# One expert product in four moves from VectorE to GpSimd in a mixture-of-experts kernel

## The chip, the cores and the metric

The kernel runs on one core of one Trainium2 chip. A core has five engines with queues of their own: TensorE (PE in the profile; its weight loads are PEld), VectorE (DVE), ScalarE (ACT), GpSimd (POOL) and SyncE (SP), which issues most of the transfers here. They meet only at semaphores. SBUF is the working memory that all engines read; PSUM holds eight banks of 128 x 512 floats, into which PE writes and which here ACT and DVE read. The metric is the device time of one execution in microseconds (us).

## The reference, cut to what matters

A self-attention over 8 images (256 tokens of 64 channels), a second attention, and then a mixture of experts, all in float32:

```python
probs = softmax(x @ gate_w + gate_b)                 # 16 experts
top_probs, top_idx = top_k(probs, 2)                 # two experts count for a token
dispatch = sum(one_hot(top_idx) * normalised(top_probs))
h1 = einsum('bsd,edh->bseh', x, w1)                  # but every expert is computed
h2 = einsum('bsd,edh->bseh', x, w2)
hidden = silu(h1) * h2
expert_out = einsum('bseh,eho->bseo', hidden, w3)
t = t + einsum('bseo,bse->bso', expert_out, dispatch)
```

The "gated product" is `silu(h1) * h2`.

## The kernel before, in words

The tokens are cut into four blocks of 512 (two images each). Each engine has its own program, and all engines walk the same loops: `attention` (the two attentions of all blocks, first 56 us), then `experts`, which runs n = 0 to 63, that is 4 blocks x 16 experts. Inside `experts` a table named `BESIDE` puts what is left of the attention and of the routing of later blocks ahead of certain n; a number such as z(3) below is step "z" of block 3.

For expert n, PE writes h1 into one of two banks (`h1_bank`) and h2 into one of two (`h2_bank`), each with two matmuls (`w_hi`, `w_lo`). ACT makes `sil = silu(h1)` (L511). DVE multiplies it with the bank of h2 into `hid` (L726; `hid` lies in the tile `probs`, so the profile writes probs<-sil,bank). The product frees the bank of h2 for expert n + 2, and h2's matmuls wait for it.

Two experts make a pair. `pair_out` on PE multiplies both `hid` by w3 into an `o_bank`; DVE weighs the bank with the routing weights `dd` into `xo` (L747), and POOL adds `xo` to `acc` (L429). `due` says after which n a pair is made: PE makes two pairs after n = 7, 11, 15 and so on, those of the four experts before the last four, and nearer at the very end (pairs 28 and 29 after n = 61, pairs 30 and 31 right after n = 63). POOL's program has no addition for the last two pairs of the last block; PE folds those `xo` and `acc` into the output bank (`finish`), DVE adds the residual (L754), SP stores.

The routing of a block runs beside the experts: on DVE the steps "top", "gap" and "route" (L686 to L718, small instructions on SBUF tiles), on POOL one small power (L422), then "rows": PE transposes `disp` (L896), ACT copies it to `dT` (L502), SP writes it to memory and reads it back, spread over partitions, as `dd` (L366, L377). The first `dd` must have landed before DVE can weigh pair 0, and DVE's program has that weighing ahead of the product of expert 8. Layer norms of later blocks ("bn2" to "z", L645 to L665 on DVE, a power on POOL, L418) run there too; z is what PE transposes in step "zT" (L874).

The order on each engine is the order in which the program is written. The lines around the change, on DVE and on POOL:

```python
dve.wait_ge(sil_ok, nth(b, e)); dve.wait_ge(h2_ready, nth(b, e))
nc.vector.tensor_tensor(hid[:, e % HIDS, :], sil[:, e % 2, :], h2_bank[e % 2][:], ALU.mult).then_inc(hid_ok, 1)
...
pool.wait_ge(xo_ok, pth(b, p))
nc.gpsimd.tensor_tensor(acc[:, b % 2], acc[:, b % 2], xo[:, p % 2, :], ALU.add).then_inc(acc_ok, 1)
```

Of the kernel before, what the change touches and what calls it, by code (L numbers as in the profile page):

```python
# [6 lines left out]
F32 = mybir.dt.float32  # L7
# [3 lines left out]
ALU = mybir.AluOpType  # L11
ACT = mybir.ActivationFunctionType
# [7 lines left out]
def conv_attn_moe_kernel(nc, x, Wf, bf, Wg, bg, Wh, bh, Wo, bo, gamma, gate_w, gate_b, w1, w2, w3, out):  # L20
# [11 lines left out]
    E = w1.shape[0]  # L32
    H = w1.shape[2]
# [8 lines left out]
    HIDS = LATE + 4  # L42
# [15 lines left out]
    with ExitStack() as ctx:  # L58
        def sb(name, shape, dt=F32):
            return ctx.enter_context(nc.sbuf_tensor(name, shape, dt))  # L60
# [4 lines left out]
        def sem(name):  # L65
            return ctx.enter_context(nc.semaphore(name))
# [28 lines left out]
        hi = sb("hi", [P, BLOCKS, N], F32R)  # L95
# [30 lines left out]

        sil = sb("sil", [P, 2, N])
        hid = probs.rearrange("p b i m n -> p (b i) (m n)")
        xo = sb("xo", [P, 2, N])
        acc = sb("acc", [P, 2, N])  # L130
        t3 = sb("t3", [P, 2, T, C])
# [3 lines left out]
        h1_bank, h2_bank, o_bank, fold_bank, dT_bank = bank[0:2], bank[2:4], bank[4:6], bank[6], bank[7]  # L135
# [38 lines left out]
        ctx_ready = sem("ctx_ready")  # L174
# [40 lines left out]
        h1_ready = sem("h1_ready")  # L215
        h2_ready = sem("h2_ready")
        sil_ok = sem("sil_ok")
        hid_ok = sem("hid_ok")

        o_ready = sem("o_ready")  # L220
        xo_ok = sem("xo_ok")
# [15 lines left out]
        def tiles(b):  # L237
            return slice(b * T, (b + 1) * T)
# [4 lines left out]
        def nth(b, e):  # L243

            return b * E + e + 1

        def pth(b, p):

            return b * PAIRS + p + 1

        def ath(b, p):

            return b * (PAIRS - 1) + p
# [41 lines left out]
        def attention(attend):  # L295
            for groups, steps in SECTIONS:
                for blocks in groups:
                    for step in steps:
                        for b in blocks:
                            attend(b, step)  # L300
            for b, steps in SECOND:
                for step in steps:
                    attend(b, step)

        def experts(attend, expert, pair, finish, apart=0):

            last = BLOCKS * E
            made = 0

            def due(k):  # L310

                late = min(LATE, 2 * (last // 4 - 1 - k // 2))
                return 4 * (k // 2) + 3 + late + apart * (k % 2)

            for n in range(last):
                for b, steps in BESIDE.get(n, []):
                    for step in steps:
                        attend(b, step)
                expert(n // E, n % E)
                while made < last // 2 and n >= due(made):  # L320
                    pair(made // PAIRS, made % PAIRS)
                    made += 1
                k = n - (E - 1) - LATE - 1 - FOLD_LATE
                if k >= 0 and k % E == 0:
                    finish(k // E)
            for k in range(made, last // 2):
                pair(k // PAIRS, k % PAIRS)
            finish(BLOCKS - 1)
# [57 lines left out]
        @block.gpsimd  # L386
        def _(pool):

            nc.gpsimd.memset(ident[:], 0.0).then_inc(pool_step, 1)
            nc.gpsimd.memset(fold[:], 0.0).then_inc(pool_step, 1)  # L390
            nc.gpsimd.iota(iota_i[:], pattern=[[1, E]], base=0, channel_multiplier=0).then_inc(pool_step, 1)
            nc.gpsimd.memset(pow_half[:], -0.5).then_inc(pool_step, 1)
            nc.gpsimd.memset(euler[:], math.e).then_inc(pool_step, 1)
            pool.wait_ge(pool_step, 5)
            nc.gpsimd.affine_select(out=ident[:], in_=ident[:], compare_op=ALU.not_equal, fill=1.0, base=0,
                                    pattern=[[-1, P]], channel_multiplier=1).then_inc(ident_ok, 1)
            nc.gpsimd.affine_select(out=fold[:], in_=fold[:], compare_op=ALU.not_equal, fill=1.0, base=0,
                                    pattern=[[-1, C]], channel_multiplier=1).then_inc(pool_step, 1)
            pool.wait_ge(pool_step, 6)
            nc.gpsimd.affine_select(out=fold[:], in_=fold[:], compare_op=ALU.not_equal, fill=1.0, base=-HALF,  # L400
                                    pattern=[[-1, C]], channel_multiplier=1).then_inc(ident_ok, 1)
            nc.gpsimd.tensor_copy(iota_e[:], iota_i[:]).then_inc(ident_ok, 1)

            def attend(b, step):
                if step == "s":

                    es = slice(4 * b, 4 * b + 4)
                    pool.wait_ge(w12_hi_ok, b + 1)
                    nc.gpsimd.tensor_tensor(w12_lo[:, es, :], w12[:, es, :], w12_hi[:, es, :].bitcast(F32),  # L409
                                            ALU.subtract).then_inc(w12_ok, 1)  # L410
                if step == "eps1":

                    pool.wait_ge(var1_ok, b + 1)
                    nc.gpsimd.tensor_tensor(rstd[:, b], var_eps[:, b], pow_half[:], ALU.pow).then_inc(rstd1_ok, 1)  # L414
                if step == "eps2":

                    pool.wait_ge(var2_ok, b + 1)
                    nc.gpsimd.tensor_tensor(rstd[:, b], var_eps[:, b], pow_half[:], ALU.pow).then_inc(rstd2_ok, 1)  # L418
                if step == "gap":

                    pool.wait_ge(gap_ok, b + 1)
                    nc.gpsimd.tensor_tensor(e2[:, tiles(b)], euler[:], gap[:, tiles(b)], ALU.pow).then_inc(e2_ok, 1)  # L422

            def add_pair(b, p):

                pool.wait_ge(xo_ok, pth(b, p))
                if p > 1:
                    pool.wait_ge(acc_ok, ath(b, p - 1))
                nc.gpsimd.tensor_tensor(acc[:, b % 2], acc[:, b % 2], xo[:, p % 2, :], ALU.add).then_inc(acc_ok, 1)  # L429

            def pair(b, p):

                if p >= 1 and not (b == BLOCKS - 1 and p >= PAIRS - 2):
                    add_pair(b, p)

            attention(attend)
            experts(attend, lambda b, e: None, pair, lambda b: None)

        @block.scalar
        def _(act):  # L440
# [64 lines left out]

            def expert(b, e):
                act.wait_ge(h1_ready, nth(b, e))

                if nth(b, e) > 2:
                    act.wait_ge(hid_ok, nth(b, e - 2))  # L510
                nc.scalar.activation(sil[:, e % 2, :], h1_bank[e % 2][:], ACT.Silu).then_inc(sil_ok, 1)  # L511

            experts(attend, expert, lambda b, p: None, lambda b: None)

# [1 line left out]
        def _(dve):  # L516
# [201 lines left out]
                    nc.vector.tensor_tensor(disp[:, ts], disp[:, ts], hot[:, 1, ts], ALU.add).then_inc(disp_ok, 1)  # L718

            def hidden(b, e):  # L720
                dve.wait_ge(sil_ok, nth(b, e))
                dve.wait_ge(h2_ready, nth(b, e))

                if nth(b, e) > HIDS:
                    dve.wait_ge(o_ready, pth(b, (e - HIDS) // 2))
                nc.vector.tensor_tensor(hid[:, e % HIDS, :], sil[:, e % 2, :], h2_bank[e % 2][:],  # L726
                                        ALU.mult).then_inc(hid_ok, 1)

            def weigh(b, p):
# [31 lines left out]
        def _(pe):  # L761
            def mm(out_, lhsT, rhs, start, stop):
                return nc.tensor.matmul(out_, lhsT, rhs, start=start, stop=stop)  # L763
# [135 lines left out]
            def pair_out(b, p):  # L899


                if (b, p) == (0, 0):
                    pe.wait_ge(ctx_ok, BLOCKS - 1)
                    pe.wait_ge(w3_in, 16)
                if (b, p) == (0, 1):
                    pe.wait_ge(lg_ok, 1)
                if pth(b, p) > 2:
                    pe.wait_ge(xo_ok, pth(b, p - 2))
                for k in range(2):
                    e = 2 * p + k  # L910
                    pe.wait_ge(hid_ok, nth(b, e))
                    last = mm(o_bank[p % 2][HALF * k:HALF * k + HALF, :], w3_sb[:, e, :], hid[:, e % HIDS, :],
                              True, True)
                last.then_inc(o_ready, 1)

            def expert(b, e):
                if e == 0:
                    pe.wait_ge(zs_ok, b + 1)
                for dst, c0, ready, freed in ((h1_bank, 0, h1_ready, sil_ok), (h2_bank, H, h2_ready, hid_ok)):

                    if nth(b, e) > 2:
                        pe.wait_ge(freed, nth(b, e - 2))
                    mm(dst[e % 2][:], w12_hi[:, e, c0:c0 + H], zs[:, b, :], True, False)
                    mm(dst[e % 2][:], w12_lo[:, e, c0:c0 + H], zs[:, b, :], False, True).then_inc(ready, 1)

# [50 lines left out]
```

## Time and profile before

| | |
|---|---|
| three runs | 177.18, 178.47, 181.75 us; median 178.47 us |
| the profiled execution | 178.46 us, of which the span from first to last instruction is 176.6 us |
| busy time in the span | PE 153.6, DVE 127.5, ACT 74.3, POOL 57.8 us |
| mean granted clock of TensorE | 0.961 of full speed |
| the chain that ended last | PE 67%, DVE 20%, DMA 5%, issue 3%, POOL 3% |

The profile is of one execution. "Busy" counts the time in which an engine runs instructions; the chain that ended last is followed back from the last instruction to whatever released each step. A wait is put down to the engine whose signal came last. Times in the rows are microseconds from the start of the span.

### The profile page before, as it was taken

The numbers are of one execution on the slowest core, as the hardware profiler recorded it, in microseconds if no ns is written. First come the engines' busy times: TensorE is split into PE (matmuls) and PEld (weight loads), VectorE is DVE, ScalarE is ACT, GpSimd is POOL, SyncE is SP. The second block draws the span as 40 slices with busy tenths as digits, with TensorE's granted clock in tenths as the row PEclk, the third lists the DMA queues.
The fourth block names the chain that finished last, engine by engine and source line by source line (L and its number), as shares of the span: only waits on it lengthen the run. The fifth ranks groups of instructions, "written<-read, shape, count | busy, mean of one in ns | idle before, by whom it ended". The sixth has DMA issues, their size and how long they took to land.

```text
span 176.6 us, 2499 instructions
## 1 busy us (share of the span) xinstructions
PE 153.6 (87%) x796; PEld 102.7 (58%) x796; DVE 127.5 (72%) x376; ACT 74.3 (42%) x124; POOL 57.8 (33%) x55
## 2 busy tenths in 40 slices
PE   2599899964998979759796997899999999999993
PEld 2448788852897955424452756456557644665552
DVE  6668990877979988594879988586657658656570
ACT  2737755552837353421422333245335334523310
POOL 3000892135013201125327342235222353504630
PEclk9969999996699999987999999999999999999999
DMA  4166700000000003892891007960029910001001
GB/s 121 27 194 196 182 4 0 0 4 0 0 0 0 6 2 89 197 195 68 189 199 32 2 10 174 202 124 1 4 73 207 206 28 0 2 4 30 2 0 30
DMA packets 13953, 12.38 MB, mean 70 GB/s; under 512 B 3636, under 2 KB 9780, under 8 KB 13940
## 3 DMA queue, kind: packets, MB, share of 16 engines
q1 hardware_dynamic: 13620, 12.21, 29.9%
q8 instruction: 6, 0.10, 0.2%
q10 hardware_dynamic: 320, 0.01, 0.1%
q14 instruction: 7, 0.06, 0.1%
HBM read 11.56 MB, written 0.66 MB: 69 GB/s over the span
## 4 chain that ended last, share of the span: by engine, by line
PE 67%; DVE 20%; DMA 5%; issue 3%; POOL 3%; ACT 1%; SPq 0%; DVEq 0%
PE bank L763 62%; DVE neg_max L612 3%; POOL rstd L414 3%; DMA dd<-dispatch_rows 2%; PE bank L780 2%; DVE stats L645 1%; DVE xo L747 1%; DMA x_sb<-in_x_dram 1%; PE bank L874 1%; DVE ks L592 1%; PE bank L896 1%; DVE probs L726 1%; DVE hot L703 1%; DVE ln L665 1%; DMA dispatch_rows<-dT 1%
## 5 line engine op out<-in xcount | busy, mean ns | idle before, releaser
L511 ACT ACTIVATE sil<-bank 128x512 f32<-128x512 f32 x64 | 38.1, 596 | 61.2 <-PE bank L763 55.1
L726 DVE TENSOR_TENSOR probs<-sil,bank 128x512 f32<-128x512 f32 x64 | 43.4, 685 | 21.4 <-ACT sil L511 21.3
L763 PE MATMUL bank<-zs,w_hi 128*128 128x512 f32 x128 | 54.2, 423 | 4.4 <-DVE probs L726 4.3
L429 POOL TENSOR_TENSOR acc<-acc,xo 128x512 f32<-128x512 f32 x26 | 33.6, 1293 | 57.2 <-DVE xo L747 57.1
L763 PE MATMUL bank<-zs,w_lo 128*128 128x512 f32 x128 | 50.7, 396 | 0.0
L763 PEld LDWEIGHTS bank<-zs,w_hi 128*128 128x128 f32 x128 | 24.1, 188 | 22.5 <-issue 11.0
L763 PE MATMUL bank<-probs,w_sb 128*64 128x512 f32 x128 | 32.8, 629 | 0.0
L763 PEld LDWEIGHTS bank<-zs,w_lo 128*128 128x128 f32 x128 | 24.2, 189 | 3.9
L747 DVE TENSOR_TENSOR xo<-bank,dd 128x512 f32<-128x512 f32 x28 | 19.2, 687 | 3.3 <-PE bank L763 2.3
L763 PEld LDWEIGHTS bank<-probs,w_sb 128*64 128x64 f32 x128 | 8.2, 141 | 16.2 <-issue 14.8
L409 POOL TENSOR_TENSOR w_lo<-dd,w_hi 128x1024 fp32r<-128x1024 f32 x4 | 9.5, 2414 | 15.7 <-ACT w_hi L470 15.7
L418 POOL TENSOR_TENSOR rstd<-var_eps,pow_half 128x4 f32<-128x4 f32 x4 | 4.4, 1088 | 14.7 <-DVE var_eps L655 14.7
L763 PE MATMUL bank<-ks,qs 128*128 128x256 f32 x32 | 9.0, 312 | 0.0
L422 POOL TENSOR_TENSOR e<-euler,gap 128x4 f32<-128x4 f32 x4 | 4.3, 1075 | 13.5 <-DVE gap L695 13.5
L446 ACT ACTIVATE qs<-bank 64x512 fp32r<-64x512 f32 x8 | 4.7, 591 | 9.2 <-PE bank L844 5.4
L414 POOL TENSOR_TENSOR rstd<-var_eps,pow_half 128x4 f32<-128x4 f32 x4 | 4.5, 1138 | 10.6 <-DVE var_eps L655 10.6
L763 PEld LDWEIGHTS bank<-ln,probs 128*128 128x128 f32 x64 | 7.5, 192 | 0.1
L763 PE MATMUL bank<-ln,probs 128*128 128x65 f32 x64 | 7.6, 272 | 0.0
L763 PEld LDWEIGHTS bank<-ks,qs 128*128 128x128 f32 x32 | 7.0, 217 | 0.2 <-issue 0.2
L575 DVE TENSOR_TENSOR qs<-bank,qs 64x512 fp32r<-64x512 f32 x8 | 5.5, 684 | 2.2 <-ACT qs L446 2.1
L844 PE MATMUL bank<-ident,ln 128*64 128x128 f32 x16 | 3.1, 347 | 4.3 <-DVE ln L665 4.3
L491 ACT ACTIVATE probs<-bank,score_bias 128x512 f32<-128x512 f32 x8 | 5.2, 684 | 3.4 <-PE bank L763 3.3
(112 smaller groups left out, 191.4 us busy)
## 6 DMA issues: line engine op xcount, KB each, us to landing
dd<-dispatch_rows SPq DMA_DIRECT2D x8, 768.0 KB, 10.3
dd<-in_L_ffn_w_dram SPq DMA_DIRECT2D x16, 128.0 KB, 2.9
dd<-dispatch_rows SPq DMA_DIRECT2D x8, 256.0 KB, 4.1
x_sb<-in_x_dram SPq DMA_DIRECT2D x4, 128.0 KB, 2.4
w_sb<-in_L_ffn_w_dram SPq DMA_DIRECT2D x1, 512.0 KB, 4.1
out_dram<-t SPq DMA_DIRECT2D x8, 64.0 KB, 4.7
dispatch_rows<-dT SPq DMA_DIRECT2D x4, 32.0 KB, 1.6
wo_aug<-in_L_conv_Wo_dram SPq DMA_DIRECT2D x2, 2.0 KB
```

The source lines that it names most:

```text
L409: nc.gpsimd.tensor_tensor(w12_lo[:, es, :], w12[:, es, :], w12_hi[:, es, :].bitcast(F32), ALU.subtract).then_inc(w12_ok, 1)
L414: nc.gpsimd.tensor_tensor(rstd[:, b], var_eps[:, b], pow_half[:], ALU.pow).then_inc(rstd1_ok, 1)
L418: nc.gpsimd.tensor_tensor(rstd[:, b], var_eps[:, b], pow_half[:], ALU.pow).then_inc(rstd2_ok, 1)
L429: nc.gpsimd.tensor_tensor(acc[:, b % 2], acc[:, b % 2], xo[:, p % 2, :], ALU.add).then_inc(acc_ok, 1)
L446: nc.scalar.activation(dst[0:HALF], src[0:HALF], ACT.Copy).then_inc(done, 1)
L491: nc.scalar.activation(probs[:, b, i].rearrange("p m n -> p (m n)"), src[:], ACT.Exp, bias=score_bias[:, 0:1], scale=SCORE_SCALE).then_inc ...
L511: nc.scalar.activation(sil[:, e % 2, :], h1_bank[e % 2][:], ACT.Silu).then_inc(sil_ok, 1)
L575: return nc.vector.tensor_tensor(dst, src[0:HALF], upper[0:HALF].bitcast(F32), ALU.subtract)
L612: nc.vector.tensor_reduce(neg_max[:, b, JT * i:JT * i + JT], src[:].rearrange("p (j n) -> p j n", j=JT), AX_X, ALU.max, negate=True).then_ ...
L726: nc.vector.tensor_tensor(hid[:, e % HIDS, :], sil[:, e % 2, :], h2_bank[e % 2][:], ALU.mult).then_inc(hid_ok, 1)
L747: nc.vector.tensor_tensor(dst, o_bank[p % 2][:], dd[:, b % 2, p, :], ALU.mult).then_inc(xo_ok, 1)
L763: return nc.tensor.matmul(out_, lhsT, rhs, start=start, stop=stop)
```

## The change

For e = 3, 7, 11 and 15 of each block (16 of the 64 experts) the product is made in another way. ACT writes silu(h1) into a part of the tile `hi` (free by then; the program calls it `pool_in`), then waits for h2 and copies h2 out of its bank into another part of `hi`. POOL multiplies the two into `hid`. DVE skips these experts. PE's h2 of expert n + 2 waits for the copy, and the pair waits for POOL's product. The two `sil` buffers now take turns over the experts that DVE still has. The pieces below belong, in this order, to the set-up, POOL (two), ACT, DVE and PE (two).

```diff
+        pool_in = hi[:].bitcast(F32).rearrange("p (k s) n -> p k s n", k=2)
...
+        def on_pool(e):
+            return e % 4 == 3
+        def pool_nth(b, e):
+            return (b * E + e + 1) // 4
+        def dve_nth(b, e):
+            return b * E + e + 1 - pool_nth(b, e)
...
+            def hidden(b, e):
+                if not on_pool(e):
+                    return
+                k = pool_nth(b, e)
+                pool.wait_ge(h2_copied, k)
+                if nth(b, e) > HIDS:
+                    pool.wait_ge(o_ready, pth(b, (e - HIDS) // 2))
+                else:
+                    pool.wait_ge(ctx_ready, e // 2 + 1)
+                nc.gpsimd.tensor_tensor(hid[:, e % HIDS, :], pool_in[:, 0, k % 2], pool_in[:, 1, k % 2],
+                                        ALU.mult).then_inc(pool_hid_ok, 1)
...
-            experts(attend, lambda b, e: None, pair, lambda b: None)
+            experts(attend, hidden, pair, lambda b: None)
...
             def expert(b, e):
                 act.wait_ge(h1_ready, nth(b, e))
-                if nth(b, e) > 2:
-                    act.wait_ge(hid_ok, nth(b, e - 2))
-                nc.scalar.activation(sil[:, e % 2, :], h1_bank[e % 2][:], ACT.Silu).then_inc(sil_ok, 1)
+                if on_pool(e):
+                    k = pool_nth(b, e)
+                    if k > 2:
+                        act.wait_ge(pool_hid_ok, k - 2)
+                    nc.scalar.activation(pool_in[:, 0, k % 2], h1_bank[e % 2][:], ACT.Silu).then_inc(sil_ok, 1)
+                    act.wait_ge(h2_ready, nth(b, e))
+                    nc.scalar.activation(pool_in[:, 1, k % 2], h2_bank[e % 2][:], ACT.Copy).then_inc(h2_copied, 1)
+                    return
+                k = dve_nth(b, e)
+                if k > 2:
+                    act.wait_ge(hid_ok, k - 2)
+                nc.scalar.activation(sil[:, k % 2, :], h1_bank[e % 2][:], ACT.Silu).then_inc(sil_ok, 1)
...
             def hidden(b, e):
+                if on_pool(e):
+                    return
...
-                    pe.wait_ge(hid_ok, nth(b, e))
+                    if on_pool(e):
+                        pe.wait_ge(pool_hid_ok, pool_nth(b, e))
+                    else:
+                        pe.wait_ge(hid_ok, dve_nth(b, e))
...
-                        pe.wait_ge(freed, nth(b, e - 2))
+                        if dst is h2_bank and on_pool((e - 2) % E):
+                            pe.wait_ge(h2_copied, pool_nth(b, e - 2))
+                        elif dst is h2_bank:
+                            pe.wait_ge(hid_ok, dve_nth(b, e - 2))
+                        else:
+                            pe.wait_ge(sil_ok, nth(b, e - 2))
```

In the order of instructions the change shows at three places. In the rows, `probs<-hi` is the new product of POOL, `probs<-sil,bank` the product of DVE, `e<-euler,gap` the small power of the routing, and what stands in brackets is what an instruction waits for.

POOL, first steps of the expert loop (n = 0 to 11), before:

```order
L418 TENSOR_TENSOR rstd<-var_eps,pow_half 128x4 [waits var2_ok] x2
L422 TENSOR_TENSOR e<-euler,gap 128x4 [waits gap_ok] x2
L429 TENSOR_TENSOR acc<-acc,xo 128x512 [waits xo_ok]
L418 TENSOR_TENSOR rstd<-var_eps,pow_half 128x4 [waits var2_ok]
L429 TENSOR_TENSOR acc<-acc,xo 128x512 [waits acc_ok,xo_ok] x4
```

The same place now:

```order
L432 TENSOR_TENSOR rstd<-var_eps,pow_half 128x4 [waits var2_ok] x2
L436 TENSOR_TENSOR e<-euler,gap 128x4 [waits gap_ok]
L448 TENSOR_TENSOR probs<-hi 128x512 [waits ctx_ready,h2_copied]
L436 TENSOR_TENSOR e<-euler,gap 128x4 [waits gap_ok]
L448 TENSOR_TENSOR probs<-hi 128x512 [waits ctx_ready,h2_copied]
L456 TENSOR_TENSOR acc<-acc,xo 128x512 [waits xo_ok]
```

The product of expert 3 stands between the powers of blocks 0 and 1, and that of expert 7 behind the power of block 1 and ahead of the first addition.

POOL, end of its program (blocks 2 and 3), before:

```order
L429 TENSOR_TENSOR acc<-acc,xo 128x512 [waits xo_ok]
L429 TENSOR_TENSOR acc<-acc,xo 128x512 [waits acc_ok,xo_ok] x6
L429 TENSOR_TENSOR acc<-acc,xo 128x512 [waits xo_ok]
L429 TENSOR_TENSOR acc<-acc,xo 128x512 [waits acc_ok,xo_ok] x4
L58 UNCONDITIONAL_BRANCH
```

The same engine's last rows now:

```order
L448 TENSOR_TENSOR probs<-hi 128x512 [waits o_ready,h2_copied]
L456 TENSOR_TENSOR acc<-acc,xo 128x512 [waits xo_ok]
L448 TENSOR_TENSOR probs<-hi 128x512 [waits o_ready,h2_copied]
L456 TENSOR_TENSOR acc<-acc,xo 128x512 [waits acc_ok,xo_ok] x4
L448 TENSOR_TENSOR probs<-hi 128x512 [waits o_ready,h2_copied]
L58 UNCONDITIONAL_BRANCH
```

The product of expert 63 is now POOL's last instruction and stands behind four additions, those of pairs 26 to 29.

DVE, routing of block 2 and step z of block 3 (n = 18 to 20), before:

```order
L715 TENSOR_TENSOR hot<-hot,share 128x64
L718 TENSOR_TENSOR disp<-disp,hot 128x64
L726 TENSOR_TENSOR probs<-sil,bank 128x512
L665 TENSOR_TENSOR ln<-tmp,rstd 128x4x64
L726 TENSOR_TENSOR probs<-sil,bank 128x512
L747 TENSOR_TENSOR xo<-bank,dd 128x512
```

The same place now:

```order
L752 TENSOR_TENSOR hot<-hot,share 128x64
L755 TENSOR_TENSOR disp<-disp,hot 128x64
L765 TENSOR_TENSOR probs<-sil,bank 128x512
L702 TENSOR_TENSOR ln<-tmp,rstd 128x4x64
L786 TENSOR_TENSOR xo<-bank,dd 128x512
```

The product of expert 19, which stood behind step z, is gone from DVE; nothing else changed places.

## Rows read from the trace of the kernel before

**Rows 1.** The page: the chain that ended last, shares by engine.
```profile
PE 67%; DVE 20%; DMA 5%; issue 3%; POOL 3%; ACT 1%; SPq 0%; DVEq 0%
```

**Rows 2.** PE's waits from 52 to 112: us in total, times, longest.
```profile
PE bank L763 <- DVE probs L726: 4.3, 3, 1.7
PE bank L896 <- DVE disp L718: 3.2, 2, 2.2
PE bank L874 <- DVE ln L665: 1.5, 2, 0.9
```

**Rows 3.** Windows: stretch, length, PE busy (instructions), granted clock, DMA share, GB/s.
```profile
111.00:160.00 49.00, 48.98 (x212) 1.00 0.36 76
```

**Rows 4.** Groups by line: count, busy us, mean ns, idle before and its cause.
```profile
L726 DVE TENSOR_TENSOR probs<-sil,bank 128x512 f32<-128x512 f32 x64 | 43.4, 685 | 21.4 <-ACT sil L511 21.3
...
L429 POOL TENSOR_TENSOR acc<-acc,xo 128x512 f32<-128x512 f32 x26 | 33.6, 1293 | 57.2 <-DVE xo L747 57.1
...
L465 ACT ACTIVATE hi<-bank 128x512 fp32r<-128x512 f32 x4 | 2.4, 599 | 0.4
```

**Rows 5.** Timeline at expert 3 and the routing of block 0: start, us, instruction, [idle before].
```profile
62.60 0.58 ACT L511 ACTIVATE sil<-bank 128x512 f32<-128x512 f32 x1
62.61 0.39 PE L763 MATMUL bank<-zs,w_lo 128*128 128x512 f32 x1
...
64.13 0.16 DVE L711 TENSOR_TENSOR share<-e,share 128x4 f32<-128x4 f32 x1
...
64.88 0.60 PE L896 MATMUL bank<-ident,disp 128*16 128x128 f32 x4 [0.94 <-DVE disp L718]
```

**Rows 6.** The chain that ended last in order of time: start, us, what.
```profile
68.35 4.38 DMA dd<-dispatch_rows
```

**Rows 7.** Timeline: DVE instructions that lie beside an addition of POOL.
```profile
74.79 1.31 POOL L429 TENSOR_TENSOR acc<-acc,xo 128x512 f32<-128x512 f32 x1 [3.86 <-DVE xo L747]
74.89 1.23 DVE L707 TENSOR_SCALAR pden<-e 128x4 f32<-128x4 f32 x1
...
99.09 1.30 POOL L429 TENSOR_TENSOR acc<-acc,xo 128x512 f32<-128x512 f32 x1 [2.38 <-DVE xo L747]
...
100.05 0.69 DVE L726 TENSOR_TENSOR probs<-sil,bank 128x512 f32<-128x512 f32 x1
...
107.84 1.29 POOL L429 TENSOR_TENSOR acc<-acc,xo 128x512 f32<-128x512 f32 x1 [3.20 <-DVE xo L747]
...
108.00 1.34 DVE L703 TENSOR_TENSOR hot<-iota_e,top_f 128x64 f32<-128x64 f32 x2
```

**Rows 8.** Timeline at expert 19 and step z of block 3.
```profile
95.85 0.40 PE L763 MATMUL bank<-zs,w_lo 128*128 128x512 f32 x1
...
97.39 0.42 DVE L665 TENSOR_TENSOR ln<-tmp,rstd 128x256 f32<-128x256 f32 x1
...
98.04 0.63 PE L874 MATMUL bank<-ident,ln 128*64 128x128 f32 x4
```

**Rows 9.** Timeline of the end, from expert 63 to the fold.
```profile
167.68 0.39 PE L763 MATMUL bank<-zs,w_lo 128*128 128x512 f32 x1
...
168.11 0.60 ACT L511 ACTIVATE sil<-bank 128x512 f32<-128x512 f32 x1 [0.33 <-PE bank L763]
168.15 0.40 PE L763 MATMUL bank<-zs,w_lo 128*128 128x512 f32 x1
...
169.01 0.68 DVE L726 TENSOR_TENSOR probs<-sil,bank 128x512 f32<-128x512 f32 x1
...
169.17 1.27 POOL L429 TENSOR_TENSOR acc<-acc,xo 128x512 f32<-128x512 f32 x1 [1.22 <-DVE xo L747]
...
169.74 0.19 PEld L763 LDWEIGHTS bank<-probs,w_sb 128*64 128x64 f32 x2 [0.22 <-DVE probs L726]
...
171.69 1.95 PE L763 MATMUL bank<-fold,xo 128*128 128x64 f32 x16
```

**Rows 10.** Windows of 1 us: PE busy (instructions), granted clock, DMA share, GB/s.
```profile
79.00:80.00 1.00, 1.00 (x4) 0.50 0.38 84
```

More of the change, by code:

```diff
@@ L218, in conv_attn_moe_kernel @@
         hid_ok = sem("hid_ok")
+        h2_copied = sem("h2_copied")
+        pool_hid_ok = sem("pool_hid_ok")
         o_ready = sem("o_ready")
@@ L725, in hidden @@
                     dve.wait_ge(o_ready, pth(b, (e - HIDS) // 2))
-                nc.vector.tensor_tensor(hid[:, e % HIDS, :], sil[:, e % 2, :], h2_bank[e % 2][:],
+                nc.vector.tensor_tensor(hid[:, e % HIDS, :], sil[:, dve_nth(b, e) % 2, :], h2_bank[e % 2][:],
                                         ALU.mult).then_inc(hid_ok, 1)
@@ L918, in expert @@
                     pe.wait_ge(zs_ok, b + 1)
-                for dst, c0, ready, freed in ((h1_bank, 0, h1_ready, sil_ok), (h2_bank, H, h2_ready, hid_ok)):
+                for dst, c0, ready in ((h1_bank, 0, h1_ready), (h2_bank, H, h2_ready)):
                     if nth(b, e) > 2:
-                        pe.wait_ge(freed, nth(b, e - 2))
+                        if dst is h2_bank and on_pool((e - 2) % E):
[4 more added lines that the diff above has]
+                            pe.wait_ge(sil_ok, nth(b, e - 2))
                     mm(dst[e % 2][:], w12_hi[:, e, c0:c0 + H], zs[:, b, :], True, False)
```

## The prediction, made before the changed kernel had run

> **What bounds the kernel now.** I read the chain that ended last first: PE has two thirds of it, DVE a fifth [rows 1]. So it has to be seen where PE waits for DVE, because only there can work taken off DVE pay. The waits of PE say it: between 52 and 112 us PE waits for the product of DVE 4.3 us in 3 places, for the routing's `disp` 3.2 us in 2 and for the layer norm 1.5 us in 2 [rows 2]. After that PE is busy for 48.98 of 49 us [rows 3]; in that stretch DVE, ACT and POOL do nothing that the end feels, and neither taking work from DVE nor giving some to POOL changes anything, as long as the new work keeps up. The change therefore is decided in two places: between 62 and 112 us, and in the last few microseconds, where pairs 30 and 31 follow expert 63 at once.
>
> **What the change takes away.** Sixteen products of 0.685 us [rows 4], 11.0 us of DVE's busy time. Where did they stand? Always last in a group of four experts, just ahead of the pairs. Nine of them lie at 111 us or later, beside a PE that never waits. Of the seven before, expert 3's stands behind the `disp` for which PE waits, 7's and 11's ahead of a weighing that waits for `dd` from memory, and those of 15, 23 and 27 ahead of a weighing that needs the pair which PE has only begun. After 19's, DVE weighs pair 6 a little earlier, which nobody awaits. None stands ahead of one of the waits of [rows 2] without another wait between. I book the gain at nothing.
>
> **What it adds on ACT.** Sixteen copies of a 128x512 bank; the nearest row is ACT's own copy of a bank into `hi`, 0.599 us [rows 4]. ACT's next silu comes after PE's pairs, so this is covered; without cover (expert 3, whose successor follows directly) silu 4 comes some 0.2 us later, ahead of a wait of DVE that is longer. Zero.
>
> **What it adds on POOL.** Sixteen products of two SBUF tiles of 128x512. The same form with ADD takes 1.293 us [rows 4]; I take 1.29. A group of four experts then holds two additions and one product, 3.9 us, on a POOL that was busy for a third of the span. In the steady part the product has the whole next group of four until its pair comes. Three places remain.
>
> *First: expert 3 beside the routing of block 0.* The second matmul of its h2 starts at 62.61 [rows 5]. From such a start to ACT is 0.43 us (167.68 to 168.11 [rows 9]), so h2 is ready at 63.04; ACT is busy with silu until 63.18 [rows 5], copies until 63.78, and POOL multiplies from about 63.85 to 65.14. On DVE the routing stands there at `share`, 64.13 [rows 5]. What becomes of it is seen where an addition of POOL already lies beside small SBUF instructions of DVE: `pden`, which works on 4 elements, took 1.23 us and ended at 76.12 with the addition that ended at 76.10; the two `hot` took 1.34 us beside another addition; a product of DVE from `sil` and a bank, at 100.05, kept its 0.69 us beside a third [rows 7]. So a DVE instruction on SBUF tiles alone that comes second waits out POOL's whole instruction, and one with a bank does not. `share` then starts at 65.14, and as PE's transpose of `disp` began 0.75 us after it (64.13 to 64.88 [rows 5]), it begins at 65.89 in place of 64.88: **1.0 us** late. Behind it hangs the chain: `dT`, the write, the read of `dd` (4.38 us in memory, [rows 6]), weighing 0, the product of expert 8 for which PE waits. It passes on whole. Bounds: 0 if DVE is never held there, 1.29 if it is held for all of POOL's product.
>
> *Second: expert 19 beside step z of block 3.* Its h2 matmul starts at 95.85 [rows 8]: ready at 96.28, copied by 96.88, POOL from 96.95 to 98.24. DVE's `ln` (two SBUF inputs, as `hot` has) would start at 97.39 and now starts at 98.24; with its 0.42 us PE's transpose comes at 98.70, not at 98.04 [rows 8]: **0.66 us**. What DVE does next (the split of block 3's z, the product of expert 20) stands behind that transpose, so nothing gives it back. Bounds: 0 and 0.9.
>
> *The other five products of this stretch* (experts 7, 11, 15, 23, 27) fall, by the same reckoning, beside instructions of DVE that read a bank or beside DVE's wait for `dd`. Zero each.
>
> The Trainium skill (SBUF — State Buffer, section Who interferes with whom) says that a DVE instruction with two SBUF inputs contends with a GpSimd instruction that reads SBUF, that the one that issues first keeps the shared port pair for its whole instruction, and that a DVE instruction with at most one SBUF input outside the two-port modes does not contend. By that rule `share` and `ln` are held and the products from a bank are not, and the sum below stays 3.7 us; read as narrowly as the rows allow, with holds only for the forms of [rows 7], it would be 2.05 us. [Rows 7] agree with the rule (1.23 and 1.34 us held, 0.69 us not).
>
> *Third: the end.* Expert 63 goes to POOL. Its h2 matmul starts at 168.15, so h2 is ready at 168.58; silu runs from 168.11 to 168.71, the copy to 169.31 [rows 9]. But POOL's queue has the addition of pair 29 ahead of the product (the second of the orders in the change), and that runs from 169.17 to 170.44, because DVE weighs pair 29 only after the product of expert 62 [rows 9]. So the product of expert 63 runs from 170.46 to 171.75. Before, DVE made it from 169.01 on, and PE loaded the weights of the pair's last matmul at 169.74, having waited 0.22 us for it [rows 9]: no slack at all. Now this is at 171.79: **2.05 us**. Behind it come, one after another, weighing 31, the folds of `acc` and of two `xo`, the residual and the store; none can start earlier. Bounds: 0.9 (if the addition were not ahead: 169.35 plus 1.29 is 170.64) and 2.2.
>
> **The sum.** 1.0 + 0.66 + 2.05 = 3.7 us on the profiled execution's own 178.46 us, which is the median of the three runs (178.47) to the hundredth: **182.2 us**, 2.1% more.
>
> **The rivals.**
> *Only the end counts.* DVE gets ahead of POOL in both places, or is held only in the forms of [rows 7]. For it: both depend on some tenths of a microsecond. Against it: POOL starts 0.28 us ahead of `share` and 0.44 us ahead of `ln`. It gives 178.46 + 2.05 = 180.5 us. Chance 0.22.
> *TensorE's clock falls at the end.* Behind the wait of 2.2 us for `disp` the granted clock was 0.50, that is 1.2 of 2.4 GHz [rows 2, 10]; behind the waits of up to 1.7 us it stayed at 1.00. At the end PE would now stand for 0.22 + 2.05, about 2.2 us. If the clock falls there, the folds run at half speed: the two of `xo` alone take 1.95 us [rows 9], the fold of `acc` about half that, so 2 to 3 us more; 184.7 us. Chance 0.18.
> *POOL holds DVE more often.* Each of the five products that I book at zero holds an instruction on the way to PE for about 0.8 us; with the sum above that is 186.2 us. For it: between 62 and 112 us DVE runs SBUF work most of the time. Chance 0.08.
> *Not slower.* The slots freed on DVE do reach PE's waits: the seven products between 62 and 112 us are 7 x 0.685 = 4.8 us, and PE's waits for DVE there are 4.3 + 3.2 + 1.5 = 9.0 us [rows 2], enough to take them in. Then 178.46 + 3.7 - 4.8 = 177.4 us; it decides from the sixth slot on that counts in full (3.7 / 0.685 = 5.4). Against it stands where these products lie (above). Chance 0.07, 0.03 of it for less than 174.9 us, which needs the holds to fail as well.
>
> **How the numbers follow.** The forecast itself has 0.45. The range runs from the case in which only the end counts, with the end near its lower bound (0.9 to 1.0 us, so 179.5), to the case of the clock at its dearest (3 us above the sum, 185.2); it leaves out "not slower" and "more often", together 0.15. A change of 2% is about what a measurement of this kernel can tell; from 178.46 us that is 182.0 on one side, 174.9 on the other. The forecast lies so near that edge that I give 0.25 of its 0.45 to slower. Slower: 0.25 + 0.18 + 0.08 = 0.51. Within 2%: 0.20 + 0.22 + 0.04 = 0.46. Faster: 0.03.
>
> **What would show it.** Right: in the routing of block 0 one of DVE's small instructions (`pden` to `disp`) of over 1 us, ending with POOL's product; `ln` of block 3 of about 1.3 us; PE's wait for `disp` near 2 us in place of 0.94; at the end POOL's addition and product back to back, and PE's last load waiting for POOL some 2 us; from 111 us until expert 63 no wait of PE. Wrong: if PE's waits for DVE between 62 and 112 us shrink, the freed slots were on the path after all; if new waits of PE for POOL or ACT show up in the steady part, the cover that I assume there is missing; if the granted clock is 0.50 in the folds, it is the case of the clock.

## The result, and the profile after

The changed kernel takes 182.24 us (median of 10 runs, 181.00 to 184.76). The kernel before, timed beside it, has a median of 179.99 us over 10 runs (177.18 to 181.97). The ratio is 1.0187, with an interval of 1.0135 to 1.0239: slower, by about 3.3 us (0.0187 x 178.46 us); the two medians lie 2.25 us apart, so the size is less certain than the sign. The ratios leave out the executions of a kernel that are more than 1.5% above its fastest, and since that drops another share of each kernel, the medians of all executions stand beside them. The profile of the changed kernel is of an execution that took 184.32 us (span 182.5 us).

Rows of a timeline are picked; what stands between them is left out.

The waits of PE in the whole expert stretch of that execution, in us, times, longest (before: [rows 2]):

```profile
PE bank L802 <- DVE probs L765: 4.1, 3, 1.7
PE bank L935 <- DVE disp L755: 3.9, 2, 2.2
PE bank L913 <- DVE ln L702: 2.0, 2, 1.4
PE bank L802 <- POOL probs L448: 1.3, 1, 1.3
```

DVE has 16 products fewer, and not one of PE's waits for DVE has shrunk by more than 0.2 us. The waits for `disp` have grown by 0.7 us, those for `ln` by 0.5 us, and a new one for POOL stands behind them, at the end. From 114 to 172 us PE never waits, as before [rows 3]:

```profile
114.00:172.00 58.00, 58.00 (x250) 1.00 0.28 60
```

The groups of the change, with mean ns of one (before: [rows 4]):

```profile
L448 POOL TENSOR_TENSOR probs<-hi 128x512 f32<-128x512 f32 x16 | 20.4, 1274 | 16.1 <-ACT hi L542 16.1
L542 ACT ACTIVATE hi<-bank 128x512 f32<-128x512 f32 x16 | 9.5, 593 | 3.5 <-PE bank L802 3.5
```

POOL's product takes 1.27 us and ACT's copy 0.59 us, where 1.29 and 0.60 were taken.

The timeline at expert 3 and the routing of block 0 (before: [rows 5]):

```profile
63.81 0.58 ACT L540 ACTIVATE hi<-bank 128x512 f32<-128x512 f32 x1
64.29 0.59 ACT L542 ACTIVATE hi<-bank 128x512 f32<-128x512 f32 x1
...
64.95 1.26 POOL L448 TENSOR_TENSOR probs<-hi 128x512 f32<-128x512 f32 x1 [2.61 <-ACT hi L542]
...
65.34 0.89 DVE L748 TENSOR_TENSOR share<-e,share 128x4 f32<-128x4 f32 x1
...
66.82 0.60 PE L935 MATMUL bank<-ident,disp 128*16 128x128 f32 x4 [1.67 <-DVE disp L755]
```

`share`, four elements wide, took 0.16 us before and takes 0.89 us now; it ends at 66.23, POOL's product at 66.21. PE waits 1.67 us for `disp` where it waited 0.94.

At expert 19 and step z of block 3 (before: [rows 8]):

```profile
97.57 1.27 POOL L448 TENSOR_TENSOR probs<-hi 128x512 f32<-128x512 f32 x1 [0.23 <-ACT hi L542]
98.02 1.10 DVE L702 TENSOR_TENSOR ln<-tmp,rstd 128x256 f32<-128x256 f32 x1
```

`ln` went from 0.42 to 1.10 us and ends 0.28 us after POOL's product. In this execution PE did not wait for it: the clock was at half near 98 us, and PE came out of the pair's matmuls only at 99.75. The wait for `ln` that grew in the list above is an earlier one, of block 2, which was 0.95 us before:

```profile
85.77 0.63 PE L913 MATMUL bank<-ident,ln 128*64 128x128 f32 x4 [1.43 <-DVE ln L702]
...
99.75 1.06 PE L913 MATMUL bank<-ident,ln 128*64 128x128 f32 x4
```

The end (before: [rows 9]):

```profile
170.77 1.93 PE L802 MATMUL bank<-probs,w_sb 128*64 128x512 f32 x6
170.90 0.59 ACT L542 ACTIVATE hi<-bank 128x512 f32<-128x512 f32 x1
171.47 1.27 POOL L456 TENSOR_TENSOR acc<-acc,xo 128x512 f32<-128x512 f32 x1 [1.21 <-DVE xo L786]
...
172.70 1.26 POOL L448 TENSOR_TENSOR probs<-hi 128x512 f32<-128x512 f32 x1
174.01 1.07 PE L802 MATMUL bank<-probs,w_sb 128*64 128x512 f32 x2 [1.31 <-POOL probs L448]
...
175.96 3.57 PE L802 MATMUL bank<-fold,xo 128*128 128x64 f32 x16
```

The copy is there at 171.5, but POOL has just begun the addition of pair 29. The product follows at 172.70. PE's matmuls stand for 1.31 us; its weight loads, which run ahead of the matmuls, wait longer for the same product:

```profile
PEld bank L802 <- POOL probs L448: 2.2, 1, 2.2
```

Before, it was 0.22 us, and PE's matmuls had no gap there. From the first matmul of the last pairs to the fold of `acc` it now takes 4.25 us, and took 2.28 us: 1.97 us more. In this execution the folds of `xo` behind it also ran at half clock, 3.57 us in place of 1.95:

```profile
177.00:178.00 1.00, 1.00 (x6) 0.50 0.00 0
```

### The profile page after: what moved, and what is told of

Same layout as the page of the kernel before. It is cut to its first block, busy times and chain, and to the rows that moved or that the text cites. A ratio compares the mean times of both kernels' runs of the same rounds, so it can differ in the third digit from the quotient of the medians.

```text
span 182.5 us, 2513 instructions
## 1 busy us (share of the span) xinstructions
PE 157.6 (86%) x796; PEld 106.8 (59%) x796; DVE 118.8 (65%) x360; ACT 82.7 (45%) x140; POOL 77.6 (43%) x71
## 4 chain that ended last, share of the span: by engine, by line
PE 66%; DVE 18%; POOL 5%; DMA 4%; issue 3%; ACT 1%; POOLq 1%; SPq 0%; DVEq 0%
PE bank L802 61%; POOL rstd L428 2%; DMA dd<-dispatch_rows 2%; POOL acc L456 2%; PE bank L819 2%; DVE xo L786 2%; PE bank L913 1%; DVE stats L682 1%; DVE probs L765 1%; DMA x_sb<-in_x_dram 1%; DVE ks L629 1%; PE bank L935 1%; DVE qs L612 1%; DVE hot L740 1%; DVE ln L702 1%
## 5 line engine op out<-in xcount | busy, mean ns | idle before, releaser
L548 ACT ACTIVATE sil<-bank 128x512 f32<-128x512 f32 x48 | 28.7, 597 | 43.9 <-PE bank L802 42.2
L765 DVE TENSOR_TENSOR probs<-sil,bank 128x512 f32<-128x512 f32 x48 | 32.6, 684 | 18.8 <-ACT sil L548 18.6
L448 POOL TENSOR_TENSOR probs<-hi 128x512 f32<-128x512 f32 x16 | 20.4, 1274 | 16.1 <-ACT hi L542 16.1
L540 ACT ACTIVATE hi<-bank 128x512 f32<-128x512 f32 x16 | 9.5, 593 | 5.0 <-PE bank L802 5.0
L542 ACT ACTIVATE hi<-bank 128x512 f32<-128x512 f32 x16 | 9.5, 593 | 3.5 <-PE bank L802 3.5
L802 PEld LDWEIGHTS bank<-ln,probs 128*128 128x128 f32 x64 | 8.2, 205 | 0.1
L802 PE MATMUL bank<-ln,probs 128*128 128x65 f32 x64 | 8.1, 283 | 0.0
```

Of the source, the lines that this page charges most:

```text
L448: nc.gpsimd.tensor_tensor(hid[:, e % HIDS, :], pool_in[:, 0, k % 2], pool_in[:, 1, k % 2], ALU.mult).then_inc(pool_hid_ok, 1)
L540: nc.scalar.activation(pool_in[:, 0, k % 2], h1_bank[e % 2][:], ACT.Silu).then_inc(sil_ok, 1)
L542: nc.scalar.activation(pool_in[:, 1, k % 2], h2_bank[e % 2][:], ACT.Copy).then_inc(h2_copied, 1)
L548: nc.scalar.activation(sil[:, k % 2, :], h1_bank[e % 2][:], ACT.Silu).then_inc(sil_ok, 1)
L765: nc.vector.tensor_tensor(hid[:, e % HIDS, :], sil[:, dve_nth(b, e) % 2, :], h2_bank[e % 2][:], ALU.mult).then_inc(hid_ok, 1)
```

## The experiments

In all of them the time is compared with the kernel before in the same set; the single costs are read from the profile of each kernel, since differences under 1 us drown in the spread of the times.

Two stretches of PE's timeline can be compared from kernel to kernel. The first runs from its transpose of a layer norm at 54 us, ahead of the experts, to its last wait for DVE near 111 us. In the profiles of the table the clock falls there once, behind the second wait for `disp`. The second runs from there to the fold of `acc`, at full clock throughout. The rows of the kernel before and of experiment 12, which is the changed kernel again:

```profile
54.09 0.63 PE L874 MATMUL bank<-ident,ln 128*64 128x128 f32 x4 [0.53 <-DVE ln L665]
111.02 0.50 PE L763 MATMUL bank<-zs,w_hi 128*128 128x512 f32 x1 [1.54 <-DVE probs L726]
170.75 1.11 PE L763 MATMUL bank<-fold,acc 128*128 128x64 f32 x8
...
54.28 0.63 PE L913 MATMUL bank<-ident,ln 128*64 128x128 f32 x4 [0.53 <-DVE ln L702]
112.48 0.51 PE L802 MATMUL bank<-zs,w_hi 128*128 128x512 f32 x1 [1.54 <-DVE probs L765]
174.22 1.10 PE L802 MATMUL bank<-fold,acc 128*128 128x64 f32 x8
```

| kernel | first stretch, us | second stretch, us |
|---|---|---|
| before | 56.93 | 59.73 |
| changed (experiment 12) | 58.20 | 61.74 |
| experiment 1 | 58.16 | 59.72 |
| experiment 3 | 57.08 | 61.70 |
| experiment 7 | 57.98 | 60.89 |
| experiment 10 | 56.94 | 59.76 |

The changed kernel is 1.27 us longer in the first stretch and 2.01 us in the second, 3.28 us in all.

### The end: experiment 1, expert 63 back on DVE

```diff
-        def on_pool(e):
-            return e % 4 == 3
+        def on_pool(b, e):
+            n = b * E + e
+            return n % 4 == 3 and n != 63
...
```

> The changed kernel, but the product of expert 63 is DVE's again (15 products on POOL). Theory (POOL's queue at the end costs 2 us, the two holds on DVE 1.7 us): PE's wait for the last weights goes from about 2.2 us back to about 0.2 us, and the time falls by 2.05 us, to a ratio of 1.009 to 1.010 against before. Rival (the loss is spread over the steady part, the end is hidden): the ratio stays near 1.019. Rival (only the end counts): ratio 1.000.

Ratio 1.0105, interval 1.0051 to 1.0159 (medians 180.43 and 179.92 us). PE's weight loads wait 0.22 us for the last product, as before the change:

```profile
PEld bank L801 <- DVE probs L764: 0.2, 1, 0.2
```

About 0.8% of the 1.9% are gone with one product of sixteen. The two intervals overlap; the second stretch of the table shows it more sharply: 59.72 us, as before the change, with the first still at 58.16.

### The end: experiment 2, expert 63 alone

```diff
-        def on_pool(e):
-            return e % 4 == 3
+        def on_pool(b, e):
+            n = b * E + e
+            return n == 63
...
```

> The kernel before, with the product of expert 63 alone moved to POOL. Theory: POOL runs it behind the addition of pair 29, PE waits about 2 us for it, ratio 1.011; everything ahead of 166 us as before. Rival (the clock falls in the fold whenever PE waits there): 2 to 3 us more, ratio about 1.025, and the granted clock is 0.50 behind the wait.

Ratio 1.0169, interval 1.0064 to 1.0273, which holds the expected 1.011 (medians 181.91 and 179.92 us, 1.1% apart). The second stretch is 61.70 us. PE's waits ahead of the end are the three of [rows 2] to the tenth (4.3, 3.2 and 1.5 us), and behind them stands the one of the end:

```profile
PE bank L801 <- POOL probs L447: 1.3, 1, 1.3
```

The folds of `xo` ran at full clock behind the same 2.20 us of waiting, so that wait does not bring the clock down each time:

```profile
177.36 1.95 PE L801 MATMUL bank<-fold,xo 128*128 128x64 f32 x16
```

### The end: experiment 7, the product ahead of the addition

```diff
                 nc.gpsimd.tensor_tensor(hid[:, e % HIDS, :], pool_in[:, 0, k % 2], pool_in[:, 1, k % 2],
                                         ALU.mult).then_inc(pool_hid_ok, 1)
+                if (b, e) == (BLOCKS - 1, E - 1):
+                    add_pair(b, PAIRS - 3)
...
-                if p >= 1 and not (b == BLOCKS - 1 and p >= PAIRS - 2):
+                if p >= 1 and not (b == BLOCKS - 1 and p >= PAIRS - 3):
                     add_pair(b, p)
```

> The changed kernel; at the end POOL makes the product of expert 63 ahead of the addition of pair 29 instead of behind it. Theory (the queue costs): the product runs as soon as ACT's copy is there, PE's wait for the last weights falls from 2.2 us to about 1.1 us, but the addition now ends later and the fold of acc and the last weighing wait for it: the end comes 0.8 us earlier than in the changed kernel, ratio about 1.014. Rival (the product itself is what is slow, wherever it stands): wait as before, no gain.

Ratio 1.0110, interval 1.0039 to 1.0181 (medians 180.81 and 179.59 us). POOL's product now starts when the copy is there, 0.80 us after the pairs' first matmul, and not 1.93 us after it:

```profile
169.72 1.93 PE L804 MATMUL bank<-probs,w_sb 128*64 128x512 f32 x6
...
170.52 1.27 POOL L448 TENSOR_TENSOR probs<-hi 128x512 f32<-128x512 f32 x1 [1.32 <-ACT hi L544]
171.74 1.26 POOL L458 TENSOR_TENSOR acc<-acc,xo 128x512 f32<-128x512 f32 x1
171.84 0.19 PEld L804 LDWEIGHTS bank<-probs,w_sb 128*64 128x64 f32 x2 [1.07 <-POOL probs L448]
```

The weight loads' wait is 1.07 us, as expected: of the 1.98 us lost there, 1.13 us were the queue and 0.85 us are POOL's slower way itself. The fold, which now waits for the addition, begins 0.8 us earlier against the pairs than in the changed kernel (3.43 us after their first matmul, against 4.25 us).

### The holds: experiment 3, POOL waits for DVE

```diff
                 pool.wait_ge(h2_copied, k)
+                if (b, e) == (0, 3):
+                    pool.wait_ge(disp_ok, 1)
+                if (b, e) == (1, 3):
+                    pool.wait_ge(z_ok, BLOCKS)
```

> The changed kernel; POOL's product of expert 3 waits until the routing of block 0 is done on DVE, that of expert 19 until step z of block 3 is done. All 16 products stay on POOL. Theory (a hold of DVE by POOL's instruction): share of block 0 is back to 0.16 us and ln of block 3 to 0.42 us, PE's wait for disp of block 0 back to 0.94 us; 1.7 us less than the changed kernel, ratio 1.010. Rival (ACT's copies make the routing late): share and PE's wait stay as they are in the changed kernel (0.89 us, 1.67 us) and so does the time.

```profile
65.26 0.16 DVE L752 TENSOR_TENSOR share<-e,share 128x4 f32<-128x4 f32 x1
...
66.01 0.60 PE L939 MATMUL bank<-ident,disp 128*16 128x128 f32 x4 [0.95 <-DVE disp L759]
66.09 1.28 POOL L452 TENSOR_TENSOR probs<-hi 128x512 f32<-128x512 f32 x1 [3.83 <-issue]
...
98.67 0.42 DVE L706 TENSOR_TENSOR ln<-tmp,rstd 128x256 f32<-128x256 f32 x1
```

Both durations and PE's wait are back to what they were before the change, with all ACT copies still there: POOL's instruction was the cause. In time (ratio 1.0179, interval 1.0079 to 1.0279; medians 181.79 and 179.92 us) the gain of 1.2 us cannot be seen. In the profile it arrives: the first stretch is 57.08 us, 1.12 us shorter than the changed kernel's, and the second, with the cost of the end still in it, 61.70 us. It was run once more beside the changed kernel.

### The holds: experiments 9 and 12, the same beside the changed kernel

Experiment 9 is the kernel of experiment 3, experiment 12 the changed kernel itself.

> The same kernel as e3 (POOL's products of experts 3 and 19 wait for DVE's routing and for step z), timed beside the changed kernel itself. The holds measured so far are 0.73 us in PE's wait for disp and 0.5 us at step z. Theory: 1.2 us less than the changed kernel timed in this same set; ratio 0.007 lower. Rival (holds show in the profile but are made up behind by the transfer of dd): no difference.

> The changed kernel itself, timed in the same set as e9, e10 and e11, so that they can be compared: ratio 1.018, PE's wait for the last weights 2.2 us, for disp of block 0 1.67 us, ln of block 3 1.1 us; whether the granted clock falls in the folds differs from one execution to the next.

Ratios 1.0172 (1.0104 to 1.0240) and 1.0133 (1.0033 to 1.0233), medians 182.32 and 182.19 us beside 179.88 us: the time does not tell them apart. In the profile of experiment 9 the clock fell a second time, behind the wait of 1.7 us near 95 us, and its first stretch is 58.45 us; so the gain shows in the profile of experiment 3, and in that of experiment 10 below, and not here. The waits repeat the first look in both. In experiment 12 PE waits 3.9 us in two places for `disp`, in experiment 9 3.2 us, and at step z 0.45 us against none:

```profile
99.50 0.62 PE L913 MATMUL bank<-ident,ln 128*64 128x128 f32 x4 [0.45 <-DVE ln L702]
```

In both the folds of `xo` ran at full clock (1.95 us) behind a wait of 2.2 us.

### The holds: experiment 4, the product of expert 3 twice

```diff
+                if (b, e) == (0, 3):
+                    nc.gpsimd.tensor_tensor(xo[:, 1, :], pool_in[:, 0, k % 2], pool_in[:, 1, k % 2], ALU.mult)
                 nc.gpsimd.tensor_tensor(hid[:, e % HIDS, :], pool_in[:, 0, k % 2], pool_in[:, 1, k % 2],
                                         ALU.mult).then_inc(pool_hid_ok, 1)
```

> The changed kernel; POOL makes the product of expert 3 twice, one behind the other (the first into a buffer that nobody reads). Theory (DVE waits out POOL's instruction): share, or the small instructions right behind it, waits out one or both: PE's wait for disp of block 0 grows from 1.67 us by 1.3 us if DVE gets no turn between the two, by up to 0.6 us if it does. Rival (the delay is ACT's or the semaphore's): no growth.

```profile
64.29 0.90 DVE L750 TENSOR_TENSOR share<-e,share 128x4 f32<-128x4 f32 x1
65.11 0.21 DVE L751 TENSOR_TENSOR disp<-hot,share 128x64 f32<-128x64 f32 x1
65.13 1.31 POOL L450 TENSOR_TENSOR probs<-hi 128x512 f32<-128x512 f32 x1
65.25 1.28 DVE L754 TENSOR_TENSOR hot<-hot,share 128x64 f32<-128x64 f32 x1
...
66.84 0.60 PE L937 MATMUL bank<-ident,disp 128*16 128x128 f32 x4 [2.75 <-DVE disp L757]
```

PE's wait grew by 1.08 us, to 2.75 (one execution). Neither of the two expected sizes is right: DVE did get in between the two products, with one instruction (`disp`, 0.21 us), and the next one (`hot`) was held for the whole second product.

### DVE's freed slots: experiments 5 and 10, all three costs taken away

The edits of experiments 1 and 3 in one kernel; experiment 10 is the same kernel again.

> The changed kernel with all three costs taken away and 15 products still on POOL: expert 63's product is DVE's, POOL's product of expert 3 waits for the routing of block 0, that of expert 19 for step z of block 3. Theory (the freed slots of DVE were worth nothing): PE's waits as in the kernel before (0.94 us and 2.2 us for disp, 0.2 us for the last weights), ratio 1.000, the interval holding 1. Rival (the freed slots do reach PE once nothing else costs): 4 us less, ratio 0.98, PE's waits for DVE between 52 and 112 us clearly under 9.0 us.

> The same kernel as e5 (15 products on POOL, none of the three costs). Theory: ratio 1.000 within 0.006. Rival (the rest of the change costs something that I have not found): ratio 1.006 or more.

The profile of experiment 10 reads, for PE, as that of the kernel before, with 15 products less on DVE:

```profile
PE bank L805 <- DVE probs L768: 4.3, 3, 1.7
PE bank L938 <- DVE disp L758: 3.2, 2, 2.2
PE bank L916 <- DVE ln L705: 1.5, 2, 0.9
```

Its span is 176.5 us, the one before 176.6 us, and its two stretches are those of the kernel before to 0.03 us. So the freed slots reach no wait of PE. The profile of experiment 5 has the same waits for `disp` and at the end, but PE waits 2.1 us for `ln` of block 2 in place of 0.95, behind a wait of DVE for `dd` of 2.6 us in place of 1.0; with none of the three costs in it, that wait differs from one execution to the next. The timed executions are not at 1.000: experiment 10 has a ratio of 1.0145 (1.0075 to 1.0216; medians 181.31 and 179.88 us), and experiment 5 gave no ratio (median 180.90 us beside 179.59 us for the kernel before). So the expected ratio was missed, and the rival of a cost not found is not excluded by the times. What makes them slower than that profiled execution, which took 178.30 us, the traces do not show; this is left open.

### Holds in the kernel before: experiment 6

```diff
                 pool.wait_ge(xo_ok, pth(b, p))
+                if (b, p) == (0, 1):
+                    pool.wait_ge(disp_ok, 2)
+                if (b, p) == (1, 1):
+                    pool.wait_ge(disp_ok, BLOCKS)
```

> The kernel before, without any product on POOL, but two of POOL's additions wait until the routing beside them is done on DVE: that of pair 1 for disp of block 1, that of pair 1 of block 1 for disp of block 3. If holds by POOL are the cause, the kernel before pays for two of them too: pden 1.23 us to 0.17 us, hot 1.34 us to 0.35 us; PE's wait for disp of block 1 from 2.2 to about 1.2 us, its wait of 1.5 us near 111 us to about 0.5 us; 2.1 us less, ratio 0.988. Rival (those instructions are slow for another reason, or the delay is made up by the transfer of dd): no change of the two durations, or of the time; ratio 1.000.

Ratio 0.9839, interval 0.9722 to 0.9957; it rests on two executions (the medians are 178.34 and 179.59 us).

```profile
74.57 0.16 DVE L711 TENSOR_SCALAR pden<-e 128x4 f32<-128x4 f32 x1
...
75.72 0.60 PE L900 MATMUL bank<-ident,disp 128*16 128x128 f32 x4 [1.15 <-DVE disp L722]
...
82.57 0.69 DVE L751 TENSOR_TENSOR xo<-bank,dd 128x512 f32<-128x512 f32 x1 [3.65 <-DMA dd<-dispatch_rows]
...
110.85 0.35 DVE L707 TENSOR_TENSOR hot<-iota_e,top_f 128x64 f32<-128x64 f32 x2
...
112.88 0.50 PE L767 MATMUL bank<-zs,w_hi 128*128 128x512 f32 x1 [0.55 <-DVE probs L730]
```

`pden` is back from 1.23 to 0.16 us and `hot` from 1.34 to 0.35 us, and PE's two waits behind them are 1.0 us shorter each. But DVE's weighing of pair 2 now waits 3.65 us for `dd` from memory, where it waited 1.0 us, and PE's longest wait for a layer norm is 3.7 us, not 0.9: what is won at the first place runs, at least in this execution, into the transfer. Its first stretch, in which the clock fell twice, is 59.06 us and not shorter than before; where the timed executions won, no trace shows.

### Holds in the kernel before: experiment 11, one of the two

Experiment 6 without its first condition.

> The kernel before, with only the addition of pair 1 of block 1 held back until the routing of block 3 is done (half of e6). PE's wait near 111 us falls from 1.5 to 0.5 us, nothing else changes: 1.0 us less, ratio 0.9945. In e6 PE's wait for the layer norm of block 2 grew where its wait for disp of block 1 shrank; if that hold's gain is given back there, e11 is as fast as e6. Rival (both holds count in full): e11 is 1 us slower than e6.

The wait near 111 us is the expected one:

```profile
111.44 0.50 PE L765 MATMUL bank<-zs,w_hi 128*128 128x512 f32 x1 [0.55 <-DVE probs L728]
```

The time is not: ratio 1.0103, interval 1.0041 to 1.0165, against 0.9945. In the profiled execution the clock fell a further time (0.50 at 96 to 98 us), behind PE's unchanged wait of 1.7 us near 95 us, and the first stretch was 57.36 us; whether that happened in the timed ones more often, by chance or because of the edit, six of them cannot say. Inconclusive.

### The version that beats both: experiment 8

Experiments 5 and 6 in one kernel.

> e5 and e6 in one: 15 products on POOL, none of them on the path, and the two additions held back. Theory: as e6, ratio 0.988, since DVE's freed slots are worth nothing even with shorter waits. Rival (with the holds gone DVE's own work is next, so that the freed slots count): 1 us or more below e6, ratio 0.98.

Ratio 0.9881, interval 0.9824 to 0.9937, over 12 runs (median 178.27 us, in a set in which the kernel before had 179.59 us). Its interval lies below 1 (the changed kernel was not in that set), and it is as fast as experiment 6, which has no product on POOL at all (178.34 us in the same set): with the holds gone too, DVE's freed slots are worth nothing that the times can show. In the profiles PE's wait for `ln` of block 2 is 2.0 us, and 3.7 us in experiment 6; the two executions differ in their clock too, so this does not say whether the freed slots had a part in it.

## Why the prediction was right, and where its terms were off

The forecast was 182.2 us and 3.7 us more than before; measured are 182.24 us, about 3.3 us more by the ratio, 2.25 us by the medians and 3.28 us in the two stretches of the profiles. That the first number fits so closely is partly luck: the profiled execution it was added to (178.46 us) lies 1.5 us under the median of the ten runs.

**Gain nothing.** Right by the profile: experiment 10, where nothing stood against a gain, takes 56.94 us from 54 to 111 us where the kernel before takes 56.93. In the changed kernel and in experiment 5 PE's waits for DVE shrank by 0.2 us at most; in experiment 8 two shrank more, by the 1.0 us each that experiment 6 has without a product on POOL. The rival "not slower" falls with this. (Of the 9.0 us of waits that it counts between 62 and 112 us, 0.5 us lie at 54 us, which changes nothing.)

**ACT and the steady part nothing.** Right by the profile: no wait of PE from 114 to 172 us, and silu's idle time is still put down to PE (42.2 of 43.9 us).

**The first hold, 1.0 us.** Right in kind, shown by experiments 3 and 4; mis-sized: PE's wait grew by 0.73 us. The step that failed is "`share` then starts at 65.14". [Rows 7] had it otherwise: `pden` did not start when POOL's addition ended, it ended with it. `share` also ends with POOL's product, so its own 0.16 us lie inside the hold and may not be added behind it. And ACT's copy starts 0.48 us after its silu, not 0.58, so POOL was 0.1 us earlier.

**The second hold, 0.66 us.** Right in kind; measured 0.45 us in PE's wait (experiment 12; in the changed kernel's first profile PE was late itself and did not wait). Experiment 12 bears out that nothing gives the holds back: they add 0.73 and 0.45 us to PE's waits, and its first stretch is 1.27 us longer. Again the held instruction was made to start after POOL's end, with 0.42 us still to go; it ended 0.28 us after it.

**The end, 2.05 us.** Right: the wait for the last weights went from 0.22 to 2.2 us, 1.98 us more. Experiment 1 takes it away, experiment 2 makes it alone, and experiment 7 shows that more than half is the queue. The second stretch is 2.01 us longer.

**Only the end counts** fell: experiment 12 repeats both holds. **POOL holds DVE more often** fell: in the changed kernel's timeline `share` and `ln` are the only instructions on PE's way that are held and were not held before. **The clock at the end** is half right: it fell behind the wait in the first profiled execution (folds of `xo` 3.57 us, 1.6 us more, not 2 to 3) and not in those of experiments 2, 3, 4, 9 and 12, which have the same wait. The prediction compared the 2.2 us with PE's waits for `disp`, but they are a wait of the weight loads; PE's matmuls stood for 1.31 us, less than the waits of 1.5 to 1.7 us that it took as harmless. Nor do the waits sort the falls: in the changed kernel's profile the clock stayed at 1.00 behind the wait of 2.2 us for `disp` and fell behind one of 1.7 us.

The rule of the Trainium skill that the prediction quoted (SBUF — State Buffer, section Who interferes with whom) is borne out for `share` and `ln`, which no row of before had shown: 0.16 to 0.89 us and 0.42 to 1.10 us. It is not borne out beside POOL's powers on 128x4 tiles, which also read SBUF (the last section). `pden`, which [rows 7] count for it, reads one tensor only, so it is no case of two SBUF inputs.

## What to carry to other kernels

Taking work from an engine pays only if the work stood ahead of a wait on the path; here none of the sixteen freed slots reached such a wait. Moving work to GpSimd cost twice here: small VectorE instructions on SBUF tiles waited out a 128x512 GpSimd instruction of 1.3 us, and the last product queued behind what GpSimd still had to do. Before adding such work, look whether the kernel already pays for such holds, and make the GpSimd instruction wait for the VectorE chain. That took PE's longer waits away (experiments 3, 6 and 11); in time it came out faster than before in experiments 6 and 8, and not in experiment 11, so its worth is not settled. And where the time of one kernel differs by more than the change costs, compare the same two instructions of PE in each profile, over stretches with the same clock.

## What the runs showed that was not expected

A held VectorE instruction does not run its whole length after GpSimd ends: the four-element `share` ended 0.02 us after POOL's product, the 128x256 `ln` 0.28 us after it, of 0.42 us. Between two GpSimd instructions that followed each other VectorE got one in (0.21 us, one case, experiment 4).

Not every GpSimd instruction held VectorE. Beside a power on 128x4 tiles, of 1.00 us, the same four-element `share` that took 0.89 us beside the product kept its 0.16 us, in the same execution of the changed kernel:

```profile
96.34 1.00 POOL L432 TENSOR_TENSOR rstd<-var_eps,pow_half 128x4 f32<-128x4 f32 x1
...
96.81 0.16 DVE L748 TENSOR_TENSOR share<-e,share 128x4 f32<-128x4 f32 x1
```

The granted clock differs between executions of one kernel (its mean over the kernel before ran from 0.940 to 0.979), and the time by more than the change costs (176.69 to 182.40 us). Part of that lies ahead of the experts: PE reaches the transpose at 54 us between 53.82 and 55.51 us in the profiles, where the change has not begun. The wait of 2.2 us at the end was followed by half clock (1.2 GHz) in one profiled execution and by full clock (2.4 GHz) in five others, and waits of 1.7 us near 95 us, which the prediction took as harmless, were followed by half clock in the changed kernel's:

```profile
98.00:99.00 1.00, 1.00 (x6) 0.50 0.00 0
```
